# Query blocks stored whole and copied per head, group 0 straight from SBUF, in an attention and FFN block on eight cores

## The edit

The scratch `QS` holds each query block as it lies in SBUF (part, row, query), so a store is one DMA with rows of 2 KB. The reordering by unit is made by the load, in twelve DMAs per group (three row blocks, four heads), each with 512 pieces of 128 bytes; before, it was made by the store, in four DMAs of 1,024 such pieces, and the load was three DMAs with rows of 8 KB. Group 0 is copied from `qhl` to `qst` and is not stored. The rotation two blocks on waits for that copy. The last two modulation pairs and a weight block change places on the queue.

In the lead, the loads of chunk 1 of x stand ahead of the weight pairs 2 and 3, its statistics are taken after pairs 1 and 2, and its root and its normalisation come sooner. In chunks 1 to 3 the late modulation products are at steps 3 to 6, two in each, where they were at 1 to 6.

```diff
-LATE_AT = {... zip(range(1, KB - 1), (1, 1, 2, 2, 1, 1))}
+LATE_AT = {... zip(range(3, KB - 1), (2, 2, 2, 2))}
-    QS = nc.dram_tensor("q_scratch", (HKV, D, 2, NT, G * QU), F32, kind="Internal").ap()
+    QS = nc.dram_tensor("q_scratch", (HKV, 2, P, TOWN), F32, kind="Internal").ap()
-        GROUP_DMA = 6
+        GROUP_DMA = 15
         def landed_rot(i):
-            return 16 * (min(i // 2 + 1, NKV) + G * max(i // 2 + 1 - NKV, 0))
+            direct = rot_no(OWN, 0)
+            return 16 * (i // 2 + 1 - (i >= direct and (i - direct) % 2 == 0))
...
                 def store(ch, m):
...
-                        for h in range(G):
-                            src = f32(qhl[h * D:(h + 1) * D, i % 2, :, :]).rearrange("d s (u r) -> d (s u) r", r=QU)
-                            dst = QS[m, :, :, :, h * QU:(h + 1) * QU].rearrange("d s u r -> d (s u) r")
-                            sp.dma_start(dst, src).then_inc(q_stored[i % 2], 16)
+                        dst = QS[m]
+                    sp.dma_start(dst.rearrange("s r t -> r s t"), f32(qhl[:, i % 2, :, :])).then_inc(q_stored[i % 2], 16)
                 def load_q(g):
                     i = rot_no(OWN, g)
-                    sp.wait_ge(q_stored[i % 2], landed_rot(i))
+                    if g:
+                        sp.wait_ge(q_stored[i % 2], landed_rot(i))
+                    else:
+                        sp.wait_ge(q_lo, i + 1)
                     for row, part in ((0, 0), (1, 0), (2, 1)):
-                        sp.dma_start(f32(qst[g % NST][row * D:(row + 1) * D, :, :]), QS[g, :, part, :, :]).then_inc(loaded[g % NST], 16)
+                        for h in range(G):
+                            head = slice(h * D, (h + 1) * D)
+                            src = QS[g, part, head, :] if g else f32(qhl[head, i % 2, part, :])
+                            dst = f32(qst[g % NST][row * D:(row + 1) * D, :, h * QU:(h + 1) * QU])
+                            sp.dma_start(dst, src.rearrange("d (u r) -> d u r", r=QU)).then_inc(loaded[g % NST], 16)
...
                 load_pair(1)
+                load_x(1, (0, 1))
                 load_kv(1)
                 load_pair(2)
-                load_x(1, (0,))
+                load_x(1, (2, 3))
                 load_pair(3)
-                load_x(1, (1,))
                 load_kv(2)
                 load_pair(4)
-                load_x(1, (2,))
                 load_pair(5)
-                load_x(1, (3,))
...
+                load_wq(5)
                 load_pair(LEAD + LATE_EARLY + 2)
-                load_wq(5)
-                load_pair(LEAD + LATE_EARLY + 3)
...
                 load_k(0)
-                store(OWN, 0)
                 load_q(0)
                 load_wq(6)
+                load_pair(LEAD + LATE_EARLY + 3)
...
-                    if k == (3 if ch == 0 else 2):          # GpSimd
+                    if k == (1 if ch == 0 else 2):
                         root(ch + 1)
...
-                    if ch == 0 and k in (4, 5):             # ScalarE, ahead of modulate
-                        norm(1, (2 * k - 8, 2 * k - 7))
                     for turn in turns_at(ch, k):
                         modulate(*turn)
+                    if ch == 0 and k in (1, 2):
+                        norm(1, (2 * k - 2, 2 * k - 1))
...
+                        if i - 2 == rot_no(OWN, 0):         # VectorE, rotate
+                            dve.wait_ge(loaded[0], 16 * GROUP_DMA)
                         dve.wait_ge(q_stored[i % 2], landed_rot(i - 2))
...
-                for k in range(1, 3):                       # VectorE, the lead
-                    mod_lead(k)
-                for a in range(TT):
-                    ins = sums_of(1, a)
-                    if a == TT - 1:
-                        stepped(ins)
-                        variance(1)
-                    mod_lead(3 + a)
-                mod_lead(LEAD - 1)
+                mod_lead(1)
+                for a in range(TT):
+                    if a == 2:
+                        mod_lead(2)
+                    ins = sums_of(1, a)
+                stepped(ins)
+                variance(1)
+                for k in range(3, LEAD):
+                    mod_lead(k)
```

More of the change, by code:

```diff
@@ L96, in rot_no @@
     return ch * KVB + m
-LATE_AT = {(ch, k): n for ch in (1, 2, 3) for k, n in zip(range(1, KB - 1), (1, 1, 2, 2, 1, 1))}
+LATE_AT = {(ch, k): n for ch in (1, 2, 3) for k, n in zip(range(3, KB - 1), (2, 2, 2, 2))}
 LATE_OWN = {1: 2, 2: 3, 3: 3}
@@ L557, in store @@
                         dst = KS[:, m * P:(m + 1) * P, ch * CH:(ch + 1) * CH]
-                        sp.dma_start(dst.rearrange("s r t -> r s t"), f32(qhl[:, i % 2, :, :])).then_inc(q_stored[i % 2], 16)
                     else:
-                        for h in range(G):
-                            src = f32(qhl[h * D:(h + 1) * D, i % 2, :, :]).rearrange("d s (u r) -> d (s u) r", r=QU)
-                            dst = QS[m, :, :, :, h * QU:(h + 1) * QU].rearrange("d s u r -> d (s u) r")
-                            sp.dma_start(dst, src).then_inc(q_stored[i % 2], 16)
+                        dst = QS[m]
+                    sp.dma_start(dst.rearrange("s r t -> r s t"), f32(qhl[:, i % 2, :, :])).then_inc(q_stored[i % 2], 16)
                 def load_q(g):
                     i = rot_no(OWN, g)
-                    sp.wait_ge(q_stored[i % 2], landed_rot(i))
+                    if g:
+                        sp.wait_ge(q_stored[i % 2], landed_rot(i))
+                    else:
+                        sp.wait_ge(q_lo, i + 1)
                     for row, part in ((0, 0), (1, 0), (2, 1)):
-                        sp.dma_start(f32(qst[g % NST][row * D:(row + 1) * D, :, :]), QS[g, :, part, :, :]).then_inc(loaded[g % NST], 16)
+                        for h in range(G):
[3 more added lines that the diff above has]
+                            sp.dma_start(dst, src.rearrange("d (u r) -> d u r", r=QU)).then_inc(loaded[g % NST], 16)
                 def load_k(g):
@@ L705, in _ @@
                 sp.wait_ge(gates_out, 16 * 2)
-                for s in q_stored:
-                    sp.wait_ge(s, landed_rot(NROT - 1))
+                for i in (NROT - 2, NROT - 1):
+                    sp.wait_ge(q_stored[i % 2], landed_rot(i))
             @block.gpsimd
@@ L965, in _ @@
                     if n == O_READ:
-                        for s in q_stored:
-                            act.wait_ge(s, landed_rot(NROT - 1))
+                        for i in (NROT - 2, NROT - 1):
+                            act.wait_ge(q_stored[i % 2], landed_rot(i))
                     if n >= O_READ and (n - O_READ) % NS == 0:
```

## What the kernel has to compute

```python
mod = (silu(c) @ wmod).reshape(2, 6, 1, 1024)        # sa, ca, ga, sb, cb, gb
h = layernorm(x) * (1 + ca) + sa                     # x: 2 x 2048 x 1024
Q = rope(h @ Wq)   # 32 heads of 32
K = rope(h @ Wk)   # 8 heads of 32, each shared by 4 query heads
V = h @ Wv
o = softmax(causal(Q @ K.T / sqrt(32))) @ V
x = x + ga * (o @ Wo)
h = layernorm(x) * (1 + cb) + sb
x = x + gb * (h @ W.T + b + lora_of_chosen_rank(h))
```

## The kernel as it stood

| | |
|---|---|
| median of 3 runs | 653.37 us (651.5 to 659.8) |
| profiled execution, its own time | 657.17 us |
| its span, slowest core (core 2) | 655.4 us |
| spans of the eight cores | 639.7 to 655.4 us |
| PE / DVE / ACT / POOL busy | 88% / 66% / 45% / 46% of the span |
| chain that ended last | PE 63%, DVE 15%, DMA 10%, ACT 4%, POOL 4%, SP's queue 3% |
| DMA packets, all / under 512 B | 57,746 / 41,249 |
| PE busy in 25 to 58 us / 58 to 155 us | 25.08 of 33 / 91.52 of 97 us |
| PE busy in 155 to 200 us / 240 to 515 us | 25.25 of 45 / 260.30 of 275 us |
| granted clock in those four stretches | 0.77, 0.98, 0.78, 0.96 |

### Profiler output for the unedited kernel

One profiled execution on the slowest core, in us unless ns is written; L12 is line 12 of the kernel. 1 busy time (PEld: TensorE's weight loads), 2 busy tenths in 40 slices (PEclk: granted clock), 3 DMA queues, 4 the chain that ended last, 5 costly groups with the idle time before them and its releaser, 6 DMA issues.

```text
span 655.4 us, 9880 instructions; the slowest of 8 cores (639.7 to 655.4 us)
## 1 busy us (share of the span) xinstructions
PE 573.5 (88%) x3796; PEld 393.2 (60%) x3796; DVE 429.4 (66%) x912; ACT 295.1 (45%) x540; POOL 304.2 (46%) x184
## 2 busy tenths in 40 slices
PE   2759999999709889999999999999997999979997
PEld 2547888888607665555545454545553557758885
DVE  5655968867658896686867777776854804494353
ACT  0326585678101025465645555565645333362200
POOL 1553575557714314647474656647375262720000
PEclk9578999999958898999999899989999899979999
DMA  8999587894979438230404031220004407520010
GB/s 210 310 335 319 186 264 271 277 307 177 298 158 175 73 66 108 33 89 2 97 1 99 1 75 25 44 56 2 1 1 116 160 1 194 200 74 0 34 64 33
DMA packets 57746, 80.84 MB, mean 123 GB/s; under 512 B 41249, under 2 KB 41505, under 8 KB 53090
## 3 DMA queue, kind: packets, MB, share of 16 engines
q1 hardware_dynamic: 57698, 80.20, 44.3%
HBM read 69.56 MB, written 10.49 MB: 122 GB/s over the span
## 4 chain that ended last, share of the span: by engine, by line
PE 63%; DVE 15%; DMA 10%; ACT 4%; POOL 4%; SPq 3%; issue 2%; DVEq 0%; ACTq 0%
PE ps L1481 11%; PE ps L1464 10%; PE ps L1441 10%; PE ps L1619 9%; DMA pair<-in_wmodT 5%; PE ps L1492 5%; PE ps L1393 4%; PE ps L1408 4%; PE ps L1428 3%; DMA stage_g<-in_wT 3%; PE ps L1516 2%; DVE ps L1160 2%; SPq L563 2%; POOL w L828 2%; DVE rden L1193 2%
## 5 line engine op out<-in xcount | busy, mean ns | idle before, releaser
L961 ACT ACTIVATE probs<-ps 128x512 f32<-128x512 f32 (+1 forms) x320 | 154.6, 537 | 143.1 <-PE ps L1464 81.8
L814 POOL TENSOR_TENSOR probs<-probs,probs 128x1920 f32<-128x1920 f32 (+3 forms) x64 | 152.4, 2383 | 128.2 <-PE ps L1481 115.4
L1441 PE MATMUL ps<-kst,qst 96*128 96x512 f32 (+2 forms) x320 | 126.5, 417 | 34.1 <-DMA qst<-q_scratch 19.7
L1157 DVE TENSOR_REDUCE maxp<-ps 128x1 f32<-128x512 f32 x192 | 125.4, 681 | 39.4 <-PE ps L1441 38.0
L1464 PE MATMUL ps<-qst,kst 98*128 98x512 f32 (+1 forms) x320 | 122.4, 402 | 3.8 <-ACT probs L961 3.6
L1441 PEld LDWEIGHTS ps<-kst,qst 96*128 96x128 f32 x320 | 63.1, 199 | 49.7 <-issue 20.1
L1464 PEld LDWEIGHTS ps<-qst,kst 98*128 98x128 f32 x320 | 61.3, 192 | 48.1 <-issue 29.7
L1160 DVE CUSTOM_DVE_ANT_0 ps<-ps,mask_f 128x128 f32<-128x128 f32 (+3 forms) x128 | 62.0, 494 | 25.0 <-PE ps L1441 24.2
L1481 PE MATMUL ps<-probs,v 128*32 128x512 f32 (+15 forms) x1024 | 78.4, 426 | 0.0
L738 POOL TENSOR_TENSOR hT<-h_full,hT 128x512 fp32r<-128x512 f32 x40 | 53.4, 1335 | 48.9 <-ACT h_full L851 48.6
L1041 DVE SCALAR_TENSOR_TENSOR pair<-pair,ps 128x1024 f32<-128x1024 f32 x48 | 56.6, 1216 | 29.7 <-DMA pair<-in_wmodT 29.5
(11 more groups left out here) (124 smaller groups left out, 709.5 us busy)
## 6 DMA issues: line engine op xcount, KB each, us to landing
pair<-in_wmodT SPq DMA_DIRECT2D x24, 1024.0 KB, 10.8
x<-in_x SPq DMA_DIRECT2D x16, 512.0 KB, 11.4
kst<-k_scratch SPq DMA_DIRECT2D x24, 256.0 KB, 7.2
qst<-q_scratch SPq DMA_DIRECT2D x24, 256.0 KB, 5.0
wq_full<-in_wq SPq DMA_DIRECT2D x8, 512.0 KB, 8.3
k_scratch<-qhl SPq DMA_DIRECT2D x8, 512.0 KB, 4.6
q_scratch<-qhl SPq DMA_DIRECT2D x32, 128.0 KB, 4.3
stage_g<-in_wo SPq DMA_DIRECT2D x8, 512.0 KB, 3.9
```

The lines of the kernel that those rows point to most:

```text
L814: nc.gpsimd.tensor_tensor(both, both, probs[second % PB][:, 2 * j + 1:NT, :, :], ALU.add).then_inc(pair_added, 1)
L961: nc.scalar.activation(probs[tile % PB][:, u0:u1, :, :].rearrange("p u h r -> p (u h r)"), s_exp[exp_buf(n)][:, 0:(u1 - u0) * P], ACT.Exp, ...
L1157: nc.vector.tensor_reduce(found, rows_in, AX.X, ALU.max).then_inc(max_taken, 1)
L1441: ins = nc.tensor.matmul(s_max[:, r % RING_BUFS, 0:(t1 - t0) * P], qst[i][0:3 * D, u, :], kst[i][0:3 * D, t0 * P:t1 * P], start=True, stop ...
```

## A guess before measuring

It took the kernel as bound by TensorE through most of its span. Gains of 4 us (query stage), 2.5 us (lead) and 0.5 us (late products) summed to 7 us, so 646.5 us, range 638.5 to 654 us.

## Measured

New time over old: 1.0135, so slower.

The change made the kernel slower, though by less than 2%: 661.71 us (median of 4 runs, 660.7 to 665.05) against 655.06 us of the kernel before in its 4 runs, ratio 1.0135, 95% interval 1.0091 to 1.0179. The ratios leave out executions in which a die of the chip ran at a lower clock than the other, so they are not those of the medians; of two experiments too few others were left for an interval.

What follows compares the result with a forecast made beforehand.

Steps and rivals of the forecast that it cites:

- the twelve loads per group cost nothing: In attention: the twelve loads have most of a 36 us group to land, so they add no time.
- The query stage, 4 us gained: Before TensorE's first round of maxima: group 0 copied straight from `qhl`, so TensorE resumes at 192.5 us against 196.31 us.
- a cap on the gain: In the query stage: the last pair of modulation weights, queued behind the copies, limits the gain; no size given.
- The lead, 2.5 us gained by normalising chunk 1 sooner: In the lead: ScalarE's normalisation of chunk 1 moves ahead of the last modulations, 2.5 us gained.
- The regrouped late modulation products, 0.5 us gained: Late modulation products: regrouping them may free another 0.5 us.
- The strongest way to the other side: Pieces back up at full rate, modulation pair lands after 196 us, stores behind second group's load hold rotations: 662 us.

## Looking back

### Why the prediction was wrong

It forecast 646.5 us (638.5 to 654), a gain of 7 us; measured were 661.71 us, a loss of 1.35%. That the time would move by less than 2% held; the direction was wrong, and the largest part of the loss had been put at zero.

- **Attention, "the twelve loads per group cost nothing": the step that cost most.** The queries of each later group of heads now come in twelve DMAs of 128-byte pieces instead of three of whole rows. The prediction asked only whether they come in time. Nearly always they did. But the loads keep SyncE busy for 8 to 13 us where three took 1.6 us, and what stands behind them moves. Two stores of gate vectors (`ga` and `gb`, put to DRAM for later), each in 1,024 runs of 4 bytes, were issued 246.0 us into the kernel before and at 252.9 us after the change (medians of eight cores; 11.3 and 15.5 us or more after the start of attention). They landed in up to 20.9 us before and 19.8 us after, and around them blocks of instructions came in up to 4.8 us before and 4.6 us after, instead of 1.0. Later, they fall closer to the start of the next group of heads. Six of eight cores stood still there for 1.8 to 4.1 us, then ran for a while at a lower granted clock (0.85 in the 46 us from the stop in one core, where a core without a stop had 1.00), and attention grew from 302.0 to 307.3 us. **This is the main cause of the loss, shown by one edit:** with the same change, but the gates stored in runs of 32 bytes (which leaves them permuted), no core stalled, attention took 300.3 us, and the ratio to the kernel before fell from 1.0135 to 1.0046 (on another chip). With the queries of groups 1 to 7 stored and loaded the old way attention took 301.2 us. So the 4-byte runs are needed for the loss, and so is something that the new loads bring. That this is the lateness of the gates fits all runs, but is not shown alone: where the gates came earlier, the loads of small pieces were gone as well. In two of the six cores (0 and 3) the stop was a wait for the keys of group 2, which also land late behind the loads; it too vanished with the 32-byte runs. How the stores stall a core stays open: in cores 2 and 5 its own had landed by 263.5 and 265.7 us, 7 us or more before the stop, so stores of other cores may be behind it; which core's stall which was not separated.
- **The query stage, 4 us gained: wrong by the modulation pair.** The gain was to come from copying group 0 within SBUF in place of a trip through DRAM. The copies landed where they were forecast (182 to 194 us; 189.18 us in the slowest core). But the last pair of modulation rows, which TensorE waits for as well, was issued behind them at 188.22 us and landed 8.8 us later. The prediction named this as a cap on the gain and gave it no time in the sum; it was in fact the end of the wait. The stop before the first round of maxima grew from 18.3 to 20.2 us, the stage by 2.3 us, so this term missed by 6.3 us, more than the one put at nothing. With the pair put back ahead of the copies the stop was 18.6 us but the stage 86.2 us, since the copies then took 16.2 us to issue and VectorE's small operations fell onto GpSimd's. With copies and loads of whole 2 KB rows, which leave out the reordering that the kernel needs, the stop was 15.4 us, the stage 79.8 us and the ratio to the kernel before 0.9997: a gain of 2 to 3 us is there, but 128-byte pieces spend it.
- **The lead, 2.5 us gained by normalising chunk 1 sooner: the gain did not come.** ScalarE's normalisation did move ahead, by 3.6 us. But x ahead on a queue that was busy throughout (the kernel before moved 328 GB/s in 25 to 58 us) puts off the last key and value weights by 3.6 us, and chunk 1 starts 2.4 us later. With the lead's part alone the queries started at 153.8 us against 152.6 us before; with the old lead and the new query path they started at 154.4 us, so whether the new lead costs anything is not shown.
- **The regrouped late modulation products, 0.5 us gained: borne out**; the stretch from chunk 1 to the queries shortened by 1.0 us (87.6 to 86.6 us), and by 0.7 us with the lead's part alone.
- **The strongest way to the other side named 662 us, and the time was that by luck.** Its modulation pair after 196 us did occur in the slowest core (197.05 us; 188.4 us in two others), its rotations held by stores did not, and it had nothing of attention.

The Trainium skill, DMA: Bandwidth & Descriptors, section Specifications, says that below 512 B the DMA does a read-modify-write. The traces agree that short runs are dear (landing of the gates 12.7 us with 4-byte, 4.7 us with 32-byte runs, core 5), but 32 B is below that bound as well and did no harm; whether the read-modify-write is the cause is not shown. The Trainium skill, Runtime: NRT & Kernel Launch, section Instruction fetch mechanics, says that engines take their instructions in 16 KiB blocks over DMA; the trace has them, as packets of 16,384 bytes on a queue of their own, and they are slower while the gates are stored in 4-byte runs.

### What to carry to other kernels

Ask of a DMA not only when its own data is needed, but how long it keeps the issuing engine, and what stands behind it on that queue, down to the smallest transfer. Transfers in runs of a few bytes are a hazard wherever they fall on a tight spot; store such vectors in the order in which they lie, and reorder them where they are read, which no run here tried. Moving a reordering from a store to a load, and skipping a trip through DRAM, gained nothing here while the number of small pieces stayed, and reordering a saturated queue only chose what came late.

### What the runs showed of the hardware

- 8 KB per core, stored in runs of 4 bytes, landed in up to 21 us, and blocks of 16 KB of instructions near by took up to 7.8 us against 1.0 us. After the change TensorE, VectorE, ScalarE and GpSimd of a core rested together for up to 3.8 us; with runs of 32 bytes the stores landed in at most 4.9 us, the blocks took at most 1.4 us, and no core stopped as a whole.
- A transfer's packets can be through long before its signal: those of the shift rows by 271 us, their last semaphore update at 277.42 us.
- Twelve copies from SBUF to SBUF with 6,144 pieces of 128 bytes took 12.0 us to issue, with 384 pieces of 2 KB 7.6 us. The Trainium skill, DMA: Bandwidth & Descriptors, section Why small descriptors are slow (HBM only), says that transfers within SBUF don't suffer the penalty of small descriptors. It speaks of the transfer; their issue did take 4.4 us longer here, and there the measurement decides, though the queue also held weights at the time. On a quiet queue, loads from DRAM with 512 pieces took 0.65 us of issue each, with 32 pieces of 2 KB 0.45 us, with 32 rows of 8 KB 0.4 us.
- VectorE operations of 0.17 us took 1.19 and 2.21 us beside GpSimd's and ended with them. This fits the Trainium skill, SBUF — State Buffer, section Who interferes with whom: the two engines share a pair of ports, and where both need it, the one that issues first holds it for its whole instruction.
